# A mixture-of-experts block whose second layer works token by feature, with the residual gathered by slot

## What was changed

The second expert layer now takes the GELU output as the stationary operand (128 features by 128 tokens, three images and some columns of the next tile or padding) and W2 as the moving one (192 columns), so y comes out token by feature: 3 tiles of 3 slots a block, 18 products of 192 columns each. The residual h is written to a DRAM buffer during attention and gathered back in the order of the slots by 27 indirect transfers of GpSimd, each of 111 rows. GpSimd adds gate times bias to it, DVE adds gate times y. Then each slot is stored by a transfer of its own, 40 rows (the output has room for 40 rows an image, and 3 rows are dropped by the caller) to a row held in a register; empty slots are stored behind the images. The routing computes for each slot which image it holds, no longer for each image its place. Only the images of the first two blocks are sorted ahead of the first block; ACT sorts the others two blocks ahead of their use. The final stage is gone, and `keep_busy(36)` is `keep_busy(8)`.

```diff
+SLOTS = BLOCKS * BI
+STILES = SLOTS // TI
+BT = BI // TI
+IR = 40
+SR = (TI - 1) * TOK + IR
+ROWS = IMAGES * TOK
...
+        h_slot = staged[0:SR, 0:STILES * DIM].rearrange("p (t d) -> p t d", d=DIM)
...
+        def store_image(eng, slot, row):
+            t, a = slot // TI, slot % TI
+            eng.dma_start(out[at(row, IR), :], h_slot[a * TOK:a * TOK + IR, t, :]).then_inc(stored, 16)
...
+            def store(n):
+                nonlocal stores
+                sp.wait_ge(h2_ready, n + 1)
...
+                    rows = images * TOK
+                    dst = h_rows[t * TT:t * TT + count * rows, :].rearrange("(t p) d -> p t d", t=count)
+                    for a, b in ((0, rows // 16 * 16), (rows // 16 * 16, rows)):
+                        sp.dma_start(dst[a:b], h[a:b, t:t + count, :]).then_inc(h_stored, 16)
+                        stores += 1
...
+            for n in range(NG - 5, NG):
...
+            sp.wait_ge(h_stored, 16 * stores)
+            sp.wait_ge(targets_ready, 1)
+            target_regs = [sp.alloc_register(f"sp_target{i}") for i in range(TI)]
+            for t in range(STILES):
+                rows = targets(sp, target_regs, t * TI)
+                sp.wait_ge(y_taken, t + 1)
+                for a in range(TI if t < STILES - BT else TI - 1):
+                    store_image(sp, t * TI + a, rows[a])
+            sp.wait_ge(stored, 16 * SLOTS)
...
+            def gather_h(t):
+                pool.indirect_dma_start(h_slot[:, t, :], None, h_rows[:],
+                                        bass.IndirectOffsetOnAxis(ap=row_i[:, t:t + 1], axis=0),
+                                        bounds_check=ROWS - 1, oob_is_err=True).then_inc(h_gathered[t % GATHERS], 16)
...
+            pool.wait_ge(rows_ready, 3)
+            pool.wait_ge(h_stored, 16 * H_STORES)
+            pool.wait_ge(w_low, NS * W_GROUPS)
+            for t in range(GATHERS):
+                gather_h(t)
+            for t in range(STILES):
+                if t >= 2:
+                    pool.wait_ge(bias_added, t - 1)
+                pool.tensor_tensor(gated_b2[t % 2][:], b2_sb[:, at(e[t // BT] * DIM, DIM)],
+                                   gate_row[:, t:t + 1].broadcast_to([SR, DIM]), ALU.mult).then_inc(bias_gated, 1)
+                pool.wait_ge(bias_gated, t + 1)
+                pool.wait_ge(h_gathered[t % GATHERS], 16 * (t // GATHERS + 1))
+                pool.tensor_tensor(h_slot[:, t, :], h_slot[:, t, :], gated_b2[t % 2][:], ALU.add)\
+                    .then_inc(bias_added, 1)
+                if t + GATHERS < STILES:
+                    gather_h(t + GATHERS)
...
-            with act.Fori(*ACT_SORTS) as b:
-                for k, to in enumerate(places(act, place_regs, b * 8)):
-                    act.activation(x_sorted[:, :, at(to, TOK)], xs[:, :, at((b * 8 + k) * TOK, TOK)], ACT.Copy)\
+            source_regs = [act.alloc_register(f"act_source{i}") for i in range(TI)]
+            def sort(slots):
+                for to, start_at in zip(slots, sources(act, source_regs, slots[0])):
+                    act.activation(x_sorted[:, :, to * TOK:(to + 1) * TOK], xs[:, :, at(start_at, TOK)], ACT.Copy)\
                         .then_inc(sorted_act, 1)
 
-            def gelu(j, e, first):
+            for j in range(2):
+                sort(range(j * BI, j * BI + OWN))
...
+            for j in range(BLOCKS):
...
+                    gelu(j, m, e[j])
+                    if m % 2 == 0 and j + 2 < BLOCKS:
+                        to = (j + 2) * BI + m // 2 * TI
+                        sort(range(to, to + TI))
+            act.wait_ge(targets_ready, 1)
+            for t in range((BLOCKS - 1) * BT, STILES):
+                rows = targets(act, source_regs[0:1], t * TI + TI - 1)
+                act.wait_ge(y_taken, t + 1)
+                store_image(act, t * TI + TI - 1, rows[0])
...
+            pe.wait_ge(taken_ready, 1)
+            pe.matmul(turn_ps[0:1, 0:SLOTS], row_index_sb[:, 0:1], taken[:, 0, :], start=True, stop=True)\
+                .then_inc(sources_spread, 1)
+            pe.wait_ge(taken_ready, 2)
+            pe.matmul(work_ps[2][0:1, 2 * SLOTS:3 * SLOTS], ones_sb[:, 0:1], taken[:, 0, :], start=True, stop=True)
+            pe.matmul(work_ps[2][0:1, 3 * SLOTS:4 * SLOTS], row_index_sb[:, SR:], taken[:, 0, :], start=True, stop=True)
+            pe.matmul(work_ps[2][0:SR, 0:SLOTS], row_index_sb[:, 0:SR], taken[:, 0, :], start=True, stop=True)
+            pe.matmul(work_ps[2][0:SR, SLOTS:2 * SLOTS], ones_sb[:], taken[:, 1, :], start=True, stop=True)\
+                .then_inc(rows_spread, 1)
+            keep_busy(8)
...
+                if j == 0 and m == FM - 1:
+                    pe.wait_ge(row_picked, 1)
+                    pe.wait_ge(targets_ready, 1)
...
+            def outputs(j, e, step):
+                t, half = j * BT + step // 2, step % 2
+                if half == 0 and t >= 2:
+                    pe.wait_ge(y_taken, t - 1)
+                for m in range(half * FM // 2, (half + 1) * FM // 2):
+                    pe.wait_ge(hid_low, j * FM + m + 1)
+                    for i, (xh, wh) in enumerate(((0, 0), (0, 1), (1, 0))):
+                        first = (((j % 2) * 2 + xh) * FM + m) * HW + step // 2 * TT
+                        mm = pe.matmul(y_ps[t % 2][:, 0:DIM], hid_flat[:, first:first + 128],
+                                       w2_hl[:, wh, at((e * FM + m) * DIM, DIM)],
+                                       start=(m == 0 and i == 0), stop=(m == FM - 1 and i == 2))
+                if half == 1:
...
+            for j in range(BLOCKS + 1):
+                if j < 2:
+                    pe.wait_ge(sorted_act, OWN * (j + 1))
+                    pe.wait_ge(sorted_dve, OWN * (j + 1))
+                    pe.wait_ge(sorted_pool, OWN * (j + 1))
+                elif j < BLOCKS:
+                    pe.wait_ge(sorted_act, 2 * OWN + BI * (j - 1))
                 for m in range(FM):
-                    hidden(j, e1, m, False)
-                    outputs(j - 1, e0, par, m, first)
...
+            dve.tensor_scalar(taken[:, 0, :], steps_sb[:, ROUND + BLOCKS:ROUND + BLOCKS + SLOTS], place[:], None, ALU.is_equal)\
+                .then_inc(taken_ready, 1)
...
-            dve.tensor_tensor(expert_i[:], begun[:, 0, :], begun[:, 1, :], ALU.add).then_inc(places_ready, 1)
...
+            dve.tensor_tensor(expert_i[:], begun[:, 0, :], begun[:, 1, :], ALU.add).then_inc(sources_ready, 1)
+            dve.wait_ge(sources_spread, 1)
+            dve.tensor_copy(source_i[:], turn_ps[0:1, 0:SLOTS]).then_inc(sources_ready, 1)
+            dve.wait_ge(taken_ready, 1)
+            dve.tensor_scalar(taken[:, 1, :], taken[:, 0, :], gate[:], None, ALU.mult).then_inc(taken_ready, 1)
+            dve.wait_ge(sources_ready, 2)
             dve.wait_ge(xt_high[1], NG)
             dve.wait_ge(xt_low[1], 2 * NG)
-            place_regs = [dve.alloc_register(f"dve_place{i}") for i in range(8)]
-            with dve.Fori(*DVE_SORTS) as b:
-                for k, to in enumerate(places(dve, place_regs, b * 8)):
-                    dve.tensor_copy(x_sorted[:, :, at(to, TOK)], xs[:, :, at((b * 8 + k) * TOK, TOK)])\
+            source_regs = [dve.alloc_register(f"dve_source{i}") for i in range(OWN)]
+            for j in range(2):
+                for k, start_at in enumerate(sources(dve, source_regs, j * BI + OWN)):
+                    to = j * BI + OWN + k
+                    dve.tensor_copy(x_sorted[:, :, to * TOK:(to + 1) * TOK], xs[:, :, at(start_at, TOK)])\
                         .then_inc(sorted_dve, 1)
-                if not first:
-                    dve.wait_ge(y_done, j * 2 - 2)
...
+            dve.wait_ge(rows_spread, 1)
+            dve.tensor_tensor(picked[:], work_ps[2][0:SR, 0:2 * SLOTS].rearrange("p (q t a) -> p q t a", q=2, a=TI),
+                              row_sel_sb[:].unsqueeze(1).unsqueeze(1).broadcast_to([SR, 2, STILES, TI]), ALU.mult)\
+                .then_inc(row_picked, 1)
+            dve.wait_ge(row_picked, 1)
...
+            dve.tensor_copy(row_i[:], summed[:, 0, :]).then_inc(rows_ready, 1)
+            dve.tensor_copy(gate_row[:], summed[:, 1, :]).then_inc(rows_ready, 1)
+            dve.tensor_scalar(gate_y[:], summed[:, 1, :], 1.0 / SPLIT, None, ALU.mult).then_inc(rows_ready, 1)
...
+            dve.tensor_tensor(target_i[:], work_ps[2][0:1, 3 * SLOTS:4 * SLOTS], empty_row[:], ALU.add).then_inc(targets_ready, 1)
...
+            def half(j, m):
+                hh, hl = (hid_hl[:, j % 2, k, m, 0:BW] for k in range(2))
+                dve.wait_ge(gelu_done, j * FM + (m + 1))
+                dve.tensor_copy(hh, hid[m % 2][:]).then_inc(hid_high, 1)
+                dve.wait_ge(hid_high, j * FM + (m + 1))
+                dve.tensor_tensor(hl, hid[m % 2][:], hh, ALU.subtract).then_inc(hid_low, 1)
+            def take(t):
+                dve.wait_ge(y_done, t + 1)
+                dve.wait_ge(bias_added, t + 1)
```

(110 more changed lines are left out.)

243 lines of the change are left out of this document (75 added, 168 removed).

## The computation

```python
h = tokens(x)                                  # patch embedding, class token, positions
h = h + attention(layernorm(h))                # 12 heads, causal, low-rank terms on both projections
# experts: each IMAGE goes to one of 3
z = layernorm(h)
scores = softmax(mean(z, axis=1) @ Wg.T)
e = argmax(scores)
hid = gelu(z @ W1[e] + b1[e])                  # 192 -> 768
y = hid @ W2[e] + b2[e]                        # 768 -> 192
out = h + scores[e] * y
```

## Where the time went without the edit

| | |
|---|---|
| time, median of 3 | 317.94 us (317.56 to 319.39) |
| time of the profiled execution, its span | 318.71 us, 316.8 us |
| PE busy (share of the span) | 293.0 us (92%) |
| DVE, ACT, POOL busy | 218.0, 142.7, 100.1 us |
| embedding and attention | from 0 to about 202 us |
| routing, sort | about 202 to 215.9 us |
| expert blocks | 215.9 to about 294 us |
| picking, turning back, adding, storing | about 294 to 316.8 us |
| mean of one GELU piece on ACT (128x333) | 541 ns |
| mean of the two split pieces on DVE (128x333) | 335 and 507 ns |
| mean of one DVE addition of gate times y to h (111x192) | 409 ns |
| mean of one ACT copy of an image's columns to x_sorted | 200 ns |

### One profiled run, no edit

One profiled execution on the slowest core, in us unless ns is written; L12 is line 12 of the kernel. 1 busy time (PEld: TensorE's weight loads), 2 busy tenths in 40 slices (PEclk: granted clock), 3 DMA queues, 4 the chain that ended last, 5 costly groups with the idle time before them and its releaser, 6 DMA issues.

```text
span 316.8 us, 8913 instructions
## 1 busy us (share of the span) xinstructions
PE 293.0 (92%) x3145; PEld 231.7 (73%) x3146; DVE 218.0 (69%) x569; ACT 142.7 (45%) x342; POOL 100.1 (32%) x165
## 2 busy tenths in 40 slices
PE   7997999999999999999999798797999999999674
PEld 2675989898989898989898676345666666666464
DVE  0347759797979797979797966685755565553454
ACT  1042355555555555555555442264544545443321
POOL 0325605454545454545454512160000000000231
PEclk9999999999999999999999799999999999999855
DMA  7795202020202020200000000000000000000034
GB/s 207 258 433 201 84 7 81 11 76 14 80 12 68 20 69 22 74 18 2 2 2 2 1 2 2 0 0 2 1 3 0 2 0 0 0 0 0 23 96 114
DMA packets 7346, 15.76 MB, mean 50 GB/s; under 512 B 2122, under 2 KB 5132, under 8 KB 7056
## 3 DMA queue, kind: packets, MB, share of 16 engines
q1 hardware_dynamic: 6346, 15.00, 14.2%
q10 hardware_dynamic: 966, 0.28, 0.4%
HBM read 13.46 MB, written 1.82 MB: 48 GB/s over the span
## 4 chain that ended last, share of the span: by engine, by line
PE 60%; DVE 13%; ACT 10%; issue 8%; DMA 3%; ACTq 2%; POOL 1%; DVEq 0%
PE work_ps L617 12%; PE turn_ps L842 7%; PE score_ps L828 6%; PE work_ps L828 6%; PE work_ps L633 5%; PE att_ps L842 5%; PE work_ps L710 4%; ACT k_x L471 4%; DMA causal_sb<-in_causal 3%; PE work_ps L654 3%; PE score_ps L606 2%; DVE xs L937 2%; DVE row_max L956 2%; PE att_ps L702 2%; PE work_ps L626 2%
## 5 line engine op out<-in xcount | busy, mean ns | idle before, releaser
L369 POOL TENSOR_TENSOR prob<-prob,inv_sum 128x444 f32<-128x444 f32 x32 | 29.8, 932 | 70.1 <-DVE inv_sum L973 70.1
L617 PE MATMUL work_ps<-early 128*111 128x192 f32 x264 | 46.7, 327 | 1.1 <-DMA early<-in_x 0.9
L617 PEld LDWEIGHTS work_ps<-early 128*111 128x111 f32 x264 | 41.9, 176 | 2.1 <-DMA early<-in_x 2.1
L476 ACT ACTIVATE prob<-prob 128x444 f32<-128x444 f32 x32 | 18.4, 574 | 52.4 <-DVE prob L961 52.4
L438 POOL TENSOR_TENSOR prob<-staged,one 128x74 f32<-128x74 f32 x21 | 6.1, 311 | 92.3 <-DVE staged L1141 81.8
L1129 DVE CAST early<-hid 128x333 f32 (+1 forms) x54 | 18.1, 335 | 23.4 <-ACT hid L570 23.2
L1131 DVE TENSOR_TENSOR early<-hid,early 128x333 f32 (+1 forms) x54 | 27.4, 507 | 7.5 <-DVE early L1129 2.1
L842 PE MATMUL turn_ps<-early,w2a_hl 128*128 128x333 f16 x162 | 31.9, 306 | 0.7 <-ACT staged L576 0.7
L654 PE MATMUL work_ps<-qkv_hl,xn_room 128*128 128x192 f16 x320 | 30.0, 246 | 0.2 <-DVE v_bd L946 0.2
L654 PEld LDWEIGHTS work_ps<-qkv_hl,xn_room 128*128 128x128 f16 x320 | 26.1, 98 | 1.5 <-DVE v_bd L946 0.4
L633 PE MATMUL work_ps<-xn_room,qkv_hl 128*128 128x222 f16 x220 | 26.5, 269 | 0.0
(11 more groups left out here) (130 smaller groups left out, 553.8 us busy)
## 6 DMA issues: line engine op xcount, KB each, us to landing
early<-in_x SPq DMA_DIRECT2D x10, 666.0 KB, 3.9
staged<-in_w SPq DMA_DIRECT2D x1, 2304.0 KB, 9.0
staged<-in_w SPq DMA_DIRECT2D x1, 1728.0 KB, 14.1
out<-h SPq DMA_DIRECT2D x10, 144.0 KB
early<-in_x SPq DMA_DIRECT2D x2, 333.0 KB, 6.8
early<-in_tok_w SPq DMA_DIRECT2D x2, 288.0 KB, 4.5
early<-in_w_in SPq DMA_DIRECT2D x1, 576.0 KB
out<-h SPq DMA_DIRECT2D x10, 22.5 KB
```

What stands on the lines that cost most here:

```text
L369: pool.tensor_tensor(pr, pr, inv_sum[i % 2][:].unsqueeze(2).broadcast_to([128, HEADS, TOK]), ALU.mult).then_inc(prob_ready, 1)
L617: mm = pe.matmul(work_ps[2][0:TT, t * DIM:(t + 1) * DIM], x_sb[n % 2][:, k, t * TT:(t + 1) * TT], tok_w_sb[:, k, :], start=(k == 0), stop= ...
```

## On the chip

New time over old: 0.9396, so faster.

The changed kernel took 299.38 us (median of 4, 299.17 to 300.47) against 318.22 us (317.56 to 319.39) for the kernel before, measured beside it. The ratio is 0.9396, with a 95% interval from 0.9369 to 0.9423: faster by 18.8 us. The profiled execution of the changed kernel has a span of 298.4 us, against 316.8 us.

A forecast was written before the change was run, and what follows sets the result against it. PE was taken to set the pace in the expert stage. The terms, 5.7 us from the sort plus 19 from the final stage minus 3.5 for rounds, gave 21 us: 317.9 becomes about 297 us, between 292 and 305.

The forecast's parts named there:

- The main cause of the gain: After the expert rounds: the final stage goes, outputs ending near 293.9 us of a 316.8 us span; 19 us saved.
- The sort: Before the first block: three image copies on each engine, first `outputs` product near 215.2 us, 5.7 us sooner.
- The longer rounds: Expert stage: nine products make 0.75 us a round against 0.70, costing about 2.5 us, small waits perhaps 1 more.
- ACT's sort copies: Expert blocks: ACT takes over the remaining sorts, claimed to fit into the 8.5 us of a block.
- the new end: After the last `outputs`: one addition, a register-addressed store and its landing, about 3.7 us.
- The named risk: Expert tiles: a gather holding GpSimd over 3 us would pace all 27 at 3.8 us, ending near 320 us.
- the first tile: Start of the expert rounds: GpSimd's work for it may hold DVE for a microsecond or two.

## Review

### Why the prediction was right, and where it was off

It forecast 297 us, between 292 and 305; 299.4 us were measured. The main cause of the gain is what it said. The second layer that gives its output token by feature makes the final stage needless. From the last product of the second layer to the end it was 22.85 us before (pick the columns, turn them back on PE, add, store) and is 7.02 us after. That is 15.8 us, in one trace against the other. With only the old sort and its 36 filler products put back into the changed kernel, 12.6 us of the gain stayed (305.8 us against 318.3 us on the same chip). Its trace has them: 15.9 us less at the end, 0.4 us less up to the first product of the second layer, 2.0 us more for the longer rounds and 1.3 us more ahead of the gating scores. One thing stays open. PE's granted clock in the old final stage was 0.81 from 295 to 300 us and 0.50 from there to the end, so part of the 22.85 us may be owed to the clock; no run has that stage at full clock.

The sort was forecast to give 5.7 us, by letting the first block start after three copies on each engine. It gave 6.4 us, from the gating scores to the first product of the second layer (18.78 to 12.36 us), and putting the old sort and its filler back cost 6.0 us in that stretch of the trace and 6.4 us in the time.

The longer rounds were forecast to cost 3.5 us: nine products of 192 columns at 83 ns for five of 333 columns, and waits. In the chain of waits the nine take 0.74 us where the five took 0.70, and from the first to the last product of the second layer it is 75.81 us against 73.07, so 2.7 us. ACT's sort copies, which the forecast took to fit beside the blocks, may be about 0.7 us of it: with all images sorted ahead of the first block it is 75.11 us.

The step that was mis-sized is the new end: one addition, a store with its row in a register and the landing of that store were forecast to take about 3.7 us, so 19 us would be saved. It measured 7.0 us, so 15.8 us saved. The landing was no problem. With one plain store for a tile the end came 2.6 us after the last addition began. What was missing in the sum is SyncE's own time for a tile. Each of its loads of three rows into registers takes 0.94 us, and each store about 0.47 us with its address arithmetic (286 ns of it the transfer instruction). From one load to the next it was 2.5 us for a tile of three stores (285.4, 287.9 and 290.4 us). While rounds are whole a tile comes every 2.9 us (two rounds of 0.71 + 0.74 us), and SyncE keeps up: between 225 and 284 us it waited for an addition 13 times. In the last block only the second layer is left, tiles come every 1.49 us, and SyncE, with a load and two stores a tile, falls behind: its last three loads began at 290.4, 292.5 and 294.9 us, and its last store went out 5.2 us after the last addition began. With the last nine rows loaded ahead of time, and nothing else changed, it went out 1.8 us after it, and the end took 3.8 us in place of 7.0. The rule would have been to compare the store's issue time with the spacing of the tiles where they come fastest, not with their mean.

On the landing itself, from the start of the last store's issue to the end of the span it is 1.8 us in the changed kernel (296.6 to 298.4) and 1.8 us with plain stores (292.6 to 294.4). The Trainium skill's page DMA: Bandwidth & Descriptors, section Anatomy of one DMA — SWDGE (gpsimd) path, puts the fixed cost of a transfer that GpSimd issues near 2.0 us, most of it at the receipt of the write. These stores were issued by SyncE, and their 1.8 us are close to that; how they divide no run here shows.

The named risk, that GpSimd would pace the tiles, did not come true. Its forecast of 2.5 us of GpSimd's time for a tile, against 2.9 us between tiles, came out (2.57 us), but by luck, since its parts missed in opposite directions. A gather was estimated at 1.5 us, a figure that no row of the kernel before could give, and holds GpSimd for 1.28 us. The two elementwise operations were put at 0.4 us each, so that the terms add up to 2.3 us only, and take 0.58 and 0.71 us. Here are the two operations between 215 and 299 us (count, then busy us and mean ns, then the idle time before them):

```profile
L483 POOL TENSOR_TENSOR staged<-staged,gated_b 114x192 f32<-114x192 f32 x27 | 19.2, 712 | 2.1
L479 POOL TENSOR_TENSOR gated_b<-b_sb,gate_row 114x192 f32<-114x192 f32 x27 | 15.5, 575 | 0.7
```

In the steady rounds from 230 to 285 us PE was busy for 54.78 us of 55. Without any gather PE did 533 products in those 55 us against 529. The margin is thin all the same: with the old sort put back the gathers began 5 us later, and GpSimd's first tiles stood in the chain of waits up to 232 us, though PE still lost only 0.7 us of the 55. That the first tile would hold DVE for a microsecond or two did not happen in the changed kernel: its trace has no wait of DVE for GpSimd in the rounds. In the first rounds of the changed kernel PE was busy 3.25 us of 4 (216 to 220 us), and the chain of waits there runs through ACT (GELU, sort copies and the loads of their rows) and then DVE's splits, not through GpSimd.

The start gave a difference that no part of the forecast had: the gating scores come 1.1 us later. The traces point to PE's clock and not to the change. All five kernels with the new second layer do the same work up to that point. The one without gathers had no stretch of low clock before it and reached it at 201.23 us; the one with nine rows loaded ahead had one (14 to 22 us) and reached it at 202.59 us; the other three had two (14 to 22 us and 178 to 186 us) and reached it at 203.21, 203.36 and 203.40 us. The kernel before had one (0.58 from 178 to 182 us) and reached it at 202.10 us. The other three executions of the changed kernel had spans of 297.1 to 297.4 us at a mean clock of 0.989 to 0.990, where the profiled one had 298.4 us at 0.985.

Taken together: 1.1 - 6.4 + 2.7 - 15.8 = -18.4 us of span, where 21 us were forecast. The end is off by 3.2 us and the start by 1.1, and the sort and the rounds, 0.7 and 0.8 us better than forecast, give part of it back. That the errors partly cancel is luck.

### What to carry to other kernels

Choose which operand of a product is stationary so that the result comes in the layout of its consumer. Here that cost 0.04 us a round and saved 16 us net at the end, where PE, DVE, ACT and GpSimd had waited for each other, for the most part at half of PE's full clock. Work that a data-dependent order needs for the first block alone should be all that stands before it; the rest fits beside the blocks, here for a price of about 0.7 us in the rounds. A queue that issues many small transfers with rows from registers is an engine with a service time, so compare it with the spacing of what it serves in the fastest stretch, and load the registers of the last ones ahead.

### What the runs showed of the hardware that was not expected

A register load on SyncE cost about the same for nine values as for three, in the one load of nine that was measured. In the kernel that loads nine rows ahead, the first load at 211.8 us is the one of nine, and its span is among those of three. First its row, then all loads of the changed kernel without that edit (27 loads of three, 846 to 1074 ns):

```profile
L311 SPq TENSOR_LOAD <-target_i x1: 962/962/962, 211.8 to 211.8; - x1
```

```profile
L311 SPq TENSOR_LOAD <-target_i x27: 846/953/1074, 212.4 to 294.9; - x27
```

The Trainium skill's page DMA: Bandwidth & Descriptors, section Latency and other measured facts, has about 600 ns as the floor of such a load. SyncE's loads lie above it (688 ns is the shortest in the kernel with nine loaded ahead). ACT's loads of one value in the last block took 280 to 546 ns and lie below it, so here the measurement decides.

GpSimd's elementwise work made a subtraction on DVE of two tensors in on-chip memory longer: from 508 to 610 ns in the mean of 230 to 290 us. Beside a gather alone it kept 0.51 us (median of 27), beside elementwise operations alone it took 0.69 us or more (all of 22). The Trainium skill's GPSIMD Engine Reference, section 1. Specifications, names contention between the two for DVE instructions with two inputs in that memory or in a mode that uses both ports, which fits the subtraction. The conversion of one tensor kept its median of 337 ns in the same stretch, and a few long ones, up to 912 ns, made the mean 380 ns; with GpSimd's 27 products back to back beside it, it took 633 ns (median of 11). The runs do not show which mode it used.

The granted clock of PE fell to the lower level for a short stretch at different places in runs of nearly the same code: from 14 to 22 us (0.78 and 0.79) and from 178 to 186 us (0.76 and 0.81) in the changed kernel, between 206 and 214 us in two of the edited ones. Each stretch ahead of the gating scores goes with about 1 us (201.23 us with none, 202.59 us with one, 203.21 to 203.40 us with two). Where it met the routing, it was 2 us more between the gating scores and the last addition (90.20 against 88.21 us), more than some edits are worth. What decides the place stays open.
